# Last stage of a one-core audio tower kernel: the additions of expert rows are ordered anew, and two row groups are added by transfers

**Profile.** The page is one execution under the profiler, slowest core; times in us unless marked ns, Lnnn a source line. Parts: engine busy times, 40 slices in busy tenths (PEclk is TensorE's granted clock), DMA queues, the critical chain, the costliest instruction groups (busy, mean ns, idle before and its releaser), DMA issues.

```text
span 1036.1 us, 23061 instructions
## 1 busy us (share of the span) xinstructions
PE 999.3 (96%) x7978; PEld 864.8 (83%) x7978; DVE 742.5 (72%) x1916; ACT 652.4 (63%) x1923; POOL 518.9 (50%) x561
## 2 busy tenths in 40 slices
PE   7989999999999999999999999999999999999996
PEld 5867888888888888888898889888887789999975
DVE  3767775787678578857858885786787766766676
ACT  4658874787578477848746884786676455555421
POOL 0025542557355556645555573656346495444533
PEclk9999999999999999999999999999999999999999
DMA  7210000101100010101011000101105726655486
GB/s 253 94 47 2 1 2 1 42 2 42 42 1 21 23 41 2 43 1 42 5 39 42 1 32 12 42 1 43 42 2 189 244 81 210 190 181 177 137 317 180
DMA packets 42536, 74.30 MB, mean 72 GB/s; under 512 B 8136, under 2 KB 27368, under 8 KB 42424
## 3 DMA queue, kind: packets, MB, share of 16 engines
q1 hardware_dynamic: 35384, 53.94, 15.9%
q0 software_dynamic: 6768, 18.88, 5.2%
q10 hardware_dynamic: 272, 0.00, 0.0%
HBM read 40.28 MB, written 32.52 MB: 70 GB/s over the span
## 4 chain that ended last, share of the span: by engine, by line
PE 76%; DVE 8%; ACT 4%; DMA 3%; issue 2%; SPq 1%; POOL 0%; POOLq 0%; DVEq 0%; ACTq 0%
PE proj_ps L73 12%; PE proj_ps L75 12%; PE proj_ps L74 12%; PE proj_ps L793 10%; PE pT_ps L780 10%; PE s_ps L762 9%; PE s_ps L73 2%; ACT prob L1090 2%; PE s_ps L75 2%; PE s_ps L74 2%; PE pT_ps L1030 1%; PE s_ps L1009 1%; DVE z L1425 1%; DMA back<-expert_out_rows 1%; DMA xg<-expert_in_rows 1%
## 5 line engine op out<-in xcount | busy, mean ns | idle before, releaser
L1090 ACT ACTIVATE prob<-s_ps,nmax 128x255 f32<-128x255 f32 x512 | 238.3, 480 | 140.1 <-DVE nmax L1298 139.1
L1795 POOL TENSOR_SCALAR prob<-prob,rinv 128x255 f32<-128x255 f32 x128 | 138.5, 1082 | 255.8 <-DVE rinv L1316 255.3
L1298 DVE TENSOR_REDUCE nmax<-s_ps 128x2 f32<-128x510 f32 x256 | 159.3, 679 | 23.3 <-PE s_ps L762 22.7
L780 PEld LDWEIGHTS pT_ps<-ident,prob 128*128 128x128 f32 x1024 | 114.6, 140 | 36.6 <-issue 28.4
L780 PE MATMUL pT_ps<-ident,prob 128*128 128x128 f32 x1024 | 136.7, 276 | 3.4 <-ACT probT L1116 3.1
L793 PE MATMUL proj_ps<-probT,v 128*64 128x256 f32 x1024 | 124.9, 386 | 0.0
L1797 POOL TENSOR_SCALAR prob<-prob,rinv 128x255 f32<-128x255 f32 x128 | 119.4, 933 | 0.0
L1305 DVE TENSOR_TENSOR qk_space<-proj_ps,qk_space 128x512 fp32r<-128x512 f32 x128 | 87.7, 685 | 34.9 <-ACT qk_space L1102 34.5
L1097 ACT ACTIVATE prob<-prob,rinv 128x255 f32<-128x255 f32 x128 | 67.1, 525 | 66.8 <-DVE rinv L1316 66.7
L762 PE MATMUL s_ps<-qk_space 64*128 64x256 f32 x1536 | 108.3, 287 | 0.4 <-DVE qk_space L1305 0.3
L1090 ACT ACTIVATION_READ_ACCUMULATOR prob<-s_ps,nmax 128x1 f32 x512 | 108.4, 212 | 0.0
(11 more groups left out here) (270 smaller groups left out, 2675.6 us busy)
## 6 DMA issues: line engine op xcount, KB each, us to landing
xg<-expert_in_rows SPq DMA_DIRECT2D x71, 130.0 KB
back<-expert_out_rows SPq DMA_DIRECT2D x7, 1024.0 KB, 14.9
xin<-in_x_dram SPq DMA_DIRECT2D x8, 512.0 KB, 4.1
z_columns<-z2T_hi SPq DMA_DIRECT2D x8, 512.0 KB, 2.6
z_columns<-z2T_lo SPq DMA_DIRECT2D x8, 512.0 KB, 3.6
z3T_hi<-z_columns SPq DMA_DIRECT2D x8, 512.0 KB, 4.2
z3T_lo<-z_columns SPq DMA_DIRECT2D x8, 512.0 KB, 5.7
out_dram<-resid SPq DMA_DIRECT2D x8, 448.0 KB
```

The lines of the kernel that those rows point to most:

```text
L780: m = pe.transpose(pT_ps[h][:, o:o + P], prob[u_par(u)][:, h, qt, kt * P:(kt + 1) * P], ident[:])
L1090: m = act.activation(prob[u_par(u)][:, h, qt, 1:N], s_ps[b][h][:, qt * N + 1:(qt + 1) * N], ACT.Exp, bias=nmax[b][:, n:n + 1], accum_out=r ...
L1298: dve.tensor_reduce(nmax[b][:, 2 * h:2 * h + 2], s_ps[b][h][:].rearrange("p (q k) -> p q k", q=2)[:, :, 1:N], AX_X, ALU.max, negate=True). ...
L1795: pool.tensor_scalar(prob[k][:, 0, 1, 1:N], prob[k][:, 0, 1, 1:N], rinv[k][:, 1:2], None, ALU.mult).then_inc(s_nA1, 1)
```

**Starting point.**

| | us |
|---|---|
| median of 3 runs | 1038.2 |
| lowest and highest | 1036.04 and 1041.13 |
| profiled execution, its own time | 1037.85 |
| its span in the profile | 1036.1 |
| TensorE busy over the span | 999.3 (96%) |
| VectorE busy | 742.5 (72%) |
| GpSimd busy | 518.9 (50%) |
| last expert tile's scatter issued, from the start | 984.8 |
| last `resid` addition by VectorE ends | 1032.3 |

**Task.**

```python
combine = zeros((n, E)).at[arange(n)[:, None], topi].add(topw)      # 2 of 8 experts for each row
h = silu(einsum('nd,edf->nef', xf, w1))
ye = einsum('nef,efd->ned', h, w2)
routed = einsum('ne,ned->nd', combine, ye)
gu = xf @ shared_gate_up
gate, up = gu[:, :F], gu[:, F:]
shared = sigmoid(xf @ shared_gate_w) * (silu(gate) * up @ shared_down)
out = hidden_before + routed + shared
```

**Change tried.** Three groups of statements change. `ADDED_BY_DMA` goes from 1 to 2, so group 1 also has its expert rows added by GpSimd's accumulating transfers, and `back[1]` is neither loaded nor added by VectorE. VectorE's two additions for a group, which stood one behind the other, are two functions now. Their places among `product` and `add_shared` are other ones.

```diff
-        ADDED_BY_DMA = 1
+        ADDED_BY_DMA = 2
...
-            def add_experts(g):
+            def add_second(g):
                 rows = resid[:, GT * g:GT * g + GT, :]
                 dve.wait_ge(s_back[g], 16)
...
                 dve.tensor_tensor(rows, rows, back[g][:, 1], ALU.add).then_inc(s_first, 1)
+
+            def add_first(g):
+                rows = resid[:, GT * g:GT * g + GT, :]
                 dve.wait_ge(s_first, g + 1 - ADDED_BY_DMA)
                 dve.tensor_tensor(rows, rows, back[g][:, 0], ALU.add).then_inc(s_all, 1)
-
 
             product(3, 0)
             product(3, 1)
             product(4, 0)
-            add_experts(1)
+            add_second(2)
             product(4, 1)
-            add_experts(2)
-            add_experts(3)
+            add_first(2)
+            add_second(3)
+            add_first(3)
+            product(5, 0)
+            add_second(4)
             add_shared(3)
-            product(5, 0)
-            add_experts(4)
             product(5, 1)
-            add_experts(5)
+            add_first(4)
             add_shared(4)
             product(6, 0)
-            add_experts(6)
+            add_second(5)
             product(6, 1)
-            add_experts(7)
+            add_first(5)
             add_shared(5)
+            add_second(6)
             product(7, 0)
+            add_first(6)
             product(7, 1)
+            add_second(7)
             add_shared(6)
+            add_first(7)
             add_shared(7)
```

**Estimate beforehand.** VectorE was taken to set the pace, leaving TensorE gaps of 5.75 us, of which 5.05 would be won. Sum: 1038.2 - 5.0 = 1033.2 us, range 1030.6 to 1037.0.

**After the run.** Change in run time: -0.49%.

| | before | after |
|---|---|---|
| median of 13 runs, us | 1037.32 | 1034.22 |
| lowest and highest, us | 1035.76 and 1043.04 | 1031.34 and 1037.53 |
| profiled execution: own time, span | 1037.85, 1036.1 | 1031.34, 1029.6 |
| VectorE busy over the span, us | 742.5 | 735.8 |
| start of product(3,0) to the end of the span, us | 50.07 | 44.25 |

The ratio is 0.9951, 95% interval 0.9937 to 0.9966: the kernel is 5.1 us faster by the ratio (3.5 to 6.5), 3.1 us by the two medians. The profiled execution is the fastest of the 13. The last row of the table is what the change can act on, and it is 5.82 us shorter; the other 0.7 us of the 6.5 between the two spans had passed before that stage began.

The account below looks back on a forecast made before the run.

Parts of the forecast that it names:

- the first gap, 1.81 us: TensorE idle at the head of group 4's shared_rows, 1.81 us, put down to VectorE's shared additions.
- The most that can be won: TensorE's four gaps ahead of shared_rows, 5.75 us in sum, are all the change can win; TensorE's own work stays.
- The gap before group 4: TensorE's gap there shrinks to some 0.5 us; VectorE must still wait for a loaded group, then add four shared tiles.
- An addition loses 0.98 us beside a low part: VectorE's 1024-column addition takes 1.22 us alone, 2.20 beside GpSimd's low part; apart, most of the 0.98 us comes back.
- VectorE was to have 3.4 + 4 to 6 us less to do: VectorE's relief from group 1's additions leaving and additions kept apart from low parts, more than TensorE's gaps hold.
- the 3.4 us: Group 1's additions leaving VectorE, 1.2 plus 2.2 us.
- The two reliefs: On VectorE: group 1's additions leave, 1.2 plus 2.2 us; additions apart from low parts regain most of 0.98 us each.
- The other side: A second accumulating transfer takes GpSimd about 1 us to issue, hitting only slack; the same bytes move.
- the way to a slower kernel: Transfers delay loads of groups 4 and 5, or hold GpSimd before group 6's low parts: 1039.5 us; slower chance 0.07.
- The starting point of three runs, 1038.2: Time in us of the kernel before, from which the forecast gain of 5.0 us was subtracted.

**Why the prediction was right.**

The main cause of the measured gain (ratio 0.9951, interval 0.9937 to 0.9966; 1037.32 to 1034.22 us by the medians) is that TensorE no longer stands idle for VectorE in the last stage: of 5.75 us in four gaps 0.42 are left. Two things did it. The gaps ahead of the last three groups' shared_rows (3.94 us) came from additions that waited out GpSimd's low parts. The gap ahead of group 4's (1.81 us) ended with group 3's load, and moving group 1 to the accumulating transfers took a load away from ahead of that one, and two additions from VectorE. The traces show which kernel has which gap (us of TensorE idle ahead of each group's shared_rows; the stage runs from VectorE's first product in it to the end of the span):

| what the kernel changes | group 4 | group 5 | group 6 | group 7 | stage shorter by | ratio |
|---|---|---|---|---|---|---|
| nothing | 1.81 | 0.82 | 1.06 | 2.06 | 0 | 1 |
| the whole change | 0.15 | 0 | 0 | 0.27 | 5.82 | 0.9951 |
| group 1 by transfers, no more | 0 | 0.43 | 1.06 | 2.06 | 2.41 | 0.9972 |
| low parts of groups 3 to 6 cut to 8 columns, no more | 2.08, then slow clock | 0 | 0 | 0 | 2.59 | 0.9956 |
| group 1 by transfers and short low parts, old order | 0 | 0 | 0 | 0.67 | 5.66 | 0.9949 |
| new order, no more | 4.53, then slow clock | 0 | 0 | 0.27 | 0.02 | 0.9989 |
| new order, group 3's shared addition two places ahead | 2.11 | 0 | 0 | 0.27 | 3.83 | 0.9956 |
| the whole change and short low parts | 1.46 | 0 | 0 | 0.26 | 4.52 | 0.9942 |

The intervals of the ratios are some 0.003 to 0.004 wide, so 0.9942 to 0.9956 cannot be told apart by them; what separates these kernels is the gaps of one trace each.

- **What bounds the stage.** The prediction read from a stretch with VectorE busy for 10.83 of 11.00 us that VectorE sets the pace. There it did: after, VectorE has 7.98 us in that stretch and TensorE 11.00. Just ahead of it the reading was incomplete. The prediction put the first gap, 1.81 us, down to VectorE's shared addition, but VectorE had itself waited for group 3's load, until 14.55 us after the first product; its own work was done just 0.52 us before the load landed. With VectorE relieved and all seven loads in place it waited until 14.82 us, and the gap stayed (2.08 us). With group 1 by transfers the addition started at 12.14 us, in the change itself at 9.94, without waiting for the load. So the gap closed because load and additions of group 1 went together; the prediction counted only the additions.
- **The most that can be won.** It took the sum of TensorE's four gaps, 5.75 us, as the limit, and forecast 5.05 of it. In the trace 5.33 us of the gaps went, and the stage became 5.82 us shorter, just more than the limit. A matmul of 512 columns is shown with 0.39 us, but the next one starts 0.23 us behind it, so each of the two gaps that closed altogether gives 0.16 us more than its shown idle time. Counted from start to start the four places give 5.65 us. The other 0.17 us stay open.
- **The gap before group 4 was forecast at 0.5 us.** A wait for a loaded group was in that figure. The gap was 0.15 in the trace of the kernel after, and 1.46 in the trace of a kernel with the same order of VectorE's work and shorter low parts, where the load of group 4 had landed later and VectorE waited 1.22 us for it. This is the term that varies.
- **An addition loses 0.98 us beside a low part.** Shown: with the low parts of groups 3 to 6 cut to 8 columns in the kernel before, and nothing else changed, all additions took 1.21 to 1.23 us, the last three gaps closed and the ratio was 0.9956 (0.9939 to 0.9974). The Trainium skill, "SBUF — State Buffer", section "SBUF: two separate sides", describes this as an exclusive lock: a VectorE instruction with two SBUF inputs and a GpSimd instruction that reads SBUF exclude one another for their whole length, and the first to start wins. The traces agree: an addition that started at 999.69, ahead of the low part at 1000.51, kept its 1.22 us. Instructions with one input in PSUM kept their time beside low parts: a shared addition at 1000.82 its 1.65 us, and a product at 993.51 its 0.69 us in the middle of a low part from 992.23 to 994.29.
- **VectorE was to have 3.4 + 4 to 6 us less to do.** Its busy time fell by 6.7 us (742.5 to 735.8), less than the least of that sum. Six additions were long in the kernel before. One of them is group 1's, which the 3.4 us hold already, so five were left to gain 0.98 us each; and one addition of the kernel after is long still (2.31 us). This size did not matter for the time, since the gaps were used up first.
- **The two reliefs do not simply add up.** Alone, the transfers gave 0.9972 and the short low parts 0.9956, together 0.9949, the same as the change. Transfers alone leave the later gaps open, short low parts alone leave the first. The order works by keeping additions and low parts apart, and by nothing else that could be measured.
- **Why the order alone gave so little.** The prediction did not see that the order depends on the second group by transfers. With seven loads instead of six, the addition of group 4 waited 1.02 us for its load and 0.8 us for a low part, and with it waited the shared addition of group 3 behind. TensorE idled 4.53 us and started again at half clock. With that shared addition moved two places ahead the stage was 3.81 us shorter, ratio 0.9956. In the change itself the one load and two additions fewer keep this wait short: 0.15 us of idle TensorE in one trace, 1.46 in the other with this order.
- **The other side.** A second accumulating transfer was to cost slack only. GpSimd's two issues took 1.92 us for both, and the low part behind them started 6.88 us after the first product, as in the kernel before (6.89). That the transfers delay the loads was named as the way to a slower kernel. The traces show the opposite for groups 3 and 4: the load of group 4, waited for until 17.89 us with seven loads, was there by 14.34 us in the change and at 15.65 in the kernel with the short low parts. Whether the transfers take back a part of that, no run isolated.
- **The time.** 1033.2 us forecast, 1034.22 measured, 1.0 us higher. The starting point of three runs, 1038.2, was 0.9 us above the median of 13. The gain of 5.05 us forecast is met by the ratio (5.1) and not by the medians (3.1), and with 3.5 to 6.5 us for the ratio the close agreement is partly luck. 13 runs of the kernel spread over 6 us, and in eight traces the start of the last stage lies anywhere from 985.4 to 990.1 us though no instruction ahead of it differs. In the latest of them 3.7 of the 4.1 us more than in the kernel before had passed at the first matmul on an expert tile (835.9 against 832.2 us). The slower executions are those with the lower granted clock: of 25 of the kernel before on one chip, the seven with 0.991 or less took 1040.3 to 1042.1 us, the six with 0.995 or more 1036.6 to 1039.8. Why the clock was lower in some of them stays open.

**What to carry to other kernels.**

Where VectorE instructions with two SBUF inputs take visibly longer than their like (here 2.20 against 1.22 us), look at what GpSimd runs at that moment, and put work that reads PSUM beside GpSimd's instruction and the other kind before or after it. In an engine that works in program order, what another engine waits for goes ahead of anything that may wait for a transfer. Before you relieve a busy engine, look whether it waits for a load itself just ahead of the gap: here 0.52 us of such a wait hid a limit that less work alone did not move. The idle time of the engine that takes over is roughly what such a move can win, so add up its gaps first, counted from start to start, and add what the clock lost behind them.

**What the runs showed of the hardware.**

The exclusion works both ways. In the kernel after an addition ran from 991.91 to 993.14, and the low part that began at 992.23 took 2.06 us instead of 1.29; the next low part, from 994.94 to 996.52, then made an addition that was due at 995.29 take 2.31 us:

```profile
991.91 1.23 DVE L1732 TENSOR_TENSOR resid<-resid,back 128x1024 f32<-128x1024 f32 x1 [0.43 <-DMA back<-expert_out_rows]
...
995.29 2.31 DVE L1732 TENSOR_TENSOR resid<-resid,back 128x1024 f32<-128x1024 f32 x1
```

```profile
992.23 2.06 POOL L1867 TENSOR_TENSOR h_lo<-h_full,h_hi 128x512 fp32r<-128x512 f32 x1
994.94 1.58 POOL L1867 TENSOR_TENSOR h_lo<-h_full,h_hi 128x512 fp32r<-128x512 f32 x1 [0.66 <-ACT h_hi L1194]
```

The end of the low part plus one addition's time is 996.52 + 1.22 = 997.74, near the 997.60 at which the addition ended: it waits and then runs at its full speed. Even a low part of 8 columns shows 0.45 us instead of 0.20 when it begins beside an addition.

The loads of the queue landed later with one more issued ahead of them. With seven loads of 1 MB the addition of the third group waited for its load until 13.8 to 14.8 us after the first product in four traces. With the first of the loads left out it never waited for it, though it started at 9.9 to 12.1 us.

A gap in TensorE's work of 4.53 us was followed by some 3 us at the lower clock level: at its end the matmuls started 0.21 us apart, and 0.12 from 1011.46 on. One of 2.08 us was followed by as much of it, and there the clock fell only when TensorE had been at work again for 1 us (matmuls 0.12 us apart from 1004.14 to 1004.97, then 15 starts 0.21 apart until 1008.17). Gaps of 2.11, 2.06 and 1.81 us were not followed by it. A gap's own length is therefore not its whole price (an estimated 1.4 us more in each of these two cases), and near 2 us the price differs from one trace to the next.
